# Two local attention layers as one written-out order of slots: the rotation's add on GpSimd, one long key buffer, shifted values by DMA

## The chip, the core and the metric

The kernel runs on one core of a Trainium2 chip. TensorE multiplies matrices into PSUM, VectorE and ScalarE work on SBUF and PSUM, GpSimd works on SBUF, and SyncE (SP) issues transfers. Each engine takes its instructions in order and waits for semaphores that the others raise. The metric is the device time of one execution in microseconds, lower being better.

## The reference, cut to what matters

A block with adaptive layer norm on x of shape (4, 1024, 128): attention over all tokens with 16 heads, then two local layers, whose result is gated and added. The change touches the local layers alone:

```python
for l in range(2):                                     # DEPTH
    q, k, v = split(shift_token(x) @ wqkv[l], 3)       # 8 heads of 64 each
    q, k = rotary_xpos(l2norm(q) * qs, l2norm(k) * ks) # q*cos*scale + rotate_half(q)*sin*scale; k likewise / scale
    # windows of 64 queries see their own 64 keys and the 64 before them, masked to j <= i <= j + 64
    o = softmax(8 * q @ k.T + mask) @ v
    x = x + o @ wo[l]
    h = layernorm(shift_token(x)) * lg + lb
    a, g = split(h @ w1[l] + b1[l], 2)                 # 341 columns each
    x = x + (a * gelu(g)) @ w2[l] + b2[l]
```

## The kernel before, in words

Up to some 807 us the program prepares its inputs, runs the attention over all tokens and finishes it (`finish_attention_phase`; its `inverse` L861 and L864, its `context` product on GpSimd L803 and its scaling L874 come up below). What follows is `transformer_phase`.

It works on tiles of 128 tokens, 64 in all (2 layers, 4 batches, 8 tiles), and on chunks of 512 tokens (4 tiles), 16 in all. A tile goes through: projection of queries and keys (L1214, into the one buffer `ps_qk`) and of values (L1163, `ps_vo`); squares on ScalarE (L1342), their sums on VectorE (L1483), clipping (L1487), logarithm and exponential on ScalarE (L1297, L1301) and three small Newton steps on VectorE (L1442 to L1447) for the inverse norms; unit vectors (L1452); cosine products (L1538, two) and sine products (L1545, four) on GpSimd and their add on VectorE (L1475); eight turns on TensorE (L1151, `ps_turn`), evicted to `q_t` and `k_t` by ScalarE (L1291, L1292); masks as a product with the identity (L1172) and 32 similarity products on top of them (L1181, `ps_sim`); maximum and subtraction on VectorE (L1463, L1467), exponentials on ScalarE (L1349); turns of the probabilities (L1193, `ps_turn` again), eviction (L1324), products with the values (L1228, L1230, `ps_sim` again), division (L1494, L1499), turns of the heads (L1205, `ps_vo` again), eviction (L1334). A window's keys are its own 64 and the 64 before, so the later half of a tile's keys is copied for the next tile (L1317). Values are evicted three times, once as they are (`v_aug`, L1310) and twice into the buffer `v_mix`, which has the halves one window later (L1311, L1312).

A chunk goes, all through the one PSUM buffer `ps_mid`, through: output projection (L1108), add (L1375, L1378), centring (L1113), square and copy, variance (L1118), root by logarithm and exponential, four norm steps on VectorE (L1395 to L1404; the first, third and fourth read SBUF through both inputs), scale (L1265), three gate products (L1127), each evicted (L1273), GELU between two table loads (L1281 to L1283), three linear products (L1136), each multiplied into `hidden` on VectorE (L1411), down projection (L1141), add (L1417). Chunk inputs are shifted by one token by two copies (L1433).

The order on every engine is written by hand. A slot is one pass over the parts of `tensor_slot`, `scalar_slot`, `vector_slot` and `gpsimd_slot`; in slot s tile s is projected, tile s-1 rotated, s-2 compared, s-3 weighed and s-4 turned back, and a chunk's steps stand at sixteen quarter positions of four slots. `iterate` writes out slots 0 to 15, 32 to 39 and 64 to 71; slots 16 to 31 and 40 to 63 are two hardware loops over eight slots. VectorE's queue holds the rotation's add of tile s-1 ahead of the norm sum of tile s.

## Time and profile before

| | us |
|---|---|
| median of three runs (lowest, highest) | 1694.36 (1692.63, 1695.75) |
| the profiled execution | 1690.39 |
| its span, first to last instruction | 1688.6 |
| TensorE busy in the span | 1465.1 (87%) |
| VectorE busy | 1298.1 (77%) |
| ScalarE busy | 1215.4 (72%) |
| GpSimd busy | 424.4 (25%) |

Busy TensorE time counts pipelined products from start to modelled end, so it is not a measure of how full the array is.

### The profile page before, as it was taken

Reading aid. Unit: us, or ns where it says so; the run is one execution under the profiler, and the core shown is the slowest. Engines: PE = TensorE matmul, PEld = TensorE weight load, DVE = VectorE, ACT = ScalarE, POOL = GpSimd, SP = SyncE. Lnnn points to the kernel's source line nnn. Section 1 sums busy time; section 2 is a strip of 40 time slices with the busy share of each in tenths; the row PEclk is TensorE's granted clock in tenths of the full one; section 3 lists DMA queues with packets and bytes.
Section 4 is the critical chain, followed back from the end, with each engine's and each line's share of the span. In section 5 each row is a group of like instructions: output and inputs, shape, how many; then the busy total and the mean of one; then the engine's idle time right before and its main releaser. Section 6 shows DMA issues by size and latency. Waiting matters only on the chain. (4 is left out here: it accounts for less than half of the span.)

```text
span 1688.6 us, 30976 instructions
## 1 busy us (share of the span) xinstructions
PE 1465.1 (87%) x10846; PEld 612.5 (36%) x10846; DVE 1298.1 (77%) x1633; ACT 1215.4 (72%) x2149; POOL 424.4 (25%) x604
## 2 busy tenths in 40 slices
PE   6679999999899999966678999888999988989875
PEld 4212222222122222212345555455555544545542
DVE  4579999999899999906467887777878776877752
ACT  4428888888788888877457767777676776667742
POOL 3312000000000000002344344343443443334410
PEclk9859999999999999998789999999999999999996
DMA  3951111111111110012000000000000000000001
GB/s 113 277 162 33 33 33 33 33 33 33 33 33 33 36 36 14 20 42 71 1 1 1 1 2 1 1 0 0 1 2 1 1 2 2 1 2 1 1 13 37
DMA packets 37522, 49.55 MB, mean 29 GB/s; under 512 B 7779, under 2 KB 19213, under 8 KB 37261
## 3 DMA queue, kind: packets, MB, share of 16 engines
q1 hardware_dynamic: 37389, 47.74, 9.8%
q8 instruction: 89, 1.46, 0.4%
q14 instruction: 44, 0.36, 0.1%
HBM read 24.26 MB, written 23.07 MB: 28 GB/s over the span
## 5 line engine op out<-in xcount | busy, mean ns | idle before, releaser
L608 DVE TENSOR_REDUCE row_max<-ps_max 128x1 f32<-128x1024 f32 x512 | 603.0, 1219 | 40.1 <-PE ps_max L643 35.6
L580 ACT ACTIVATE probs<-ps_score 128x512 f32<-128x512 f32 x1024 | 528.8, 603 | 91.4 <-PE ps_score L670 91.2
L643 PE MATMUL ps_max<-k_stack,q_stack 48*128 48x512 bf16 x1024 | 352.5, 400 | 12.3 <-PEq L82 7.8
L670 PE MATMUL ps_score<-q_stack,k_stack 51*128 51x512 bf16 x1024 | 310.9, 386 | 36.3 <-ACT probs L580 24.7
L1538 POOL TENSOR_TENSOR turned<-unit,table 128x512 f32<-128x512 f32 x128 | 160.3, 1274 | 485.3 <-DVE unit L1452 485.3
L684 PE MATMUL ps_out<-probs,v_slots 128*16 128x512 f32 x2048 | 274.6, 603 | 0.0
L670 PEld LDWEIGHTS ps_score<-q_stack,k_stack 51*128 51x128 bf16 x1024 | 76.4, 94 | 365.7 <-ACT probs L580 320.0
L1475 DVE TENSOR_TENSOR turned<-turned,turn_sin 128x1024 f32<-128x1024 f32 x64 | 78.4, 1225 | 134.5 <-POOL turn_sin L1545 134.5
L1545 POOL TENSOR_TENSOR turn_sin<-unit,table 128x256 f32<-128x256 f32 x256 | 178.0, 730 | 0.0
L504 POOL TENSOR_TENSOR max_parts<-zeros,row_max 128x16 bf16<-128x16 f32 x32 | 7.4, 231 | 583.3 <-DVE row_max L608 583.3
L1214 PE MATMUL ps_qk<-wqkv,shifted 128*128 128x512 f32 x256 | 123.8, 607 | 4.2 <-DVE unit L1452 4.2
L643 PEld LDWEIGHTS ps_max<-k_stack,q_stack 48*128 48x128 bf16 x1024 | 75.1, 94 | 108.3 <-DVE row_max L608 97.4
L1151 PE MATMUL ps_turn<-identity,turned 128*128 128x128 f32 x512 | 79.9, 306 | 32.0 <-DVE turned L1475 24.9
L1228 PE MATMUL ps_sim<-v_mix,probs_t 128*64 128x65 f32 x1024 | 75.3, 227 | 31.3 <-ACT probs_t L1324 31.0
L1291 ACT ACTIVATE q_t<-ps_turn 128x512 f32<-128x512 f32 x64 | 37.9, 593 | 87.4 <-PE ps_turn L1151 86.9
L1228 PEld LDWEIGHTS ps_sim<-v_mix,probs_t 128*64 128x64 f32 x1024 | 66.1, 140 | 80.9 <-ACT probs_t L1324 44.5
L1342 ACT ACTIVATE f_squares<-ps_qk 128x1024 f32<-128x1024 f32 x64 | 65.7, 1026 | 40.2 <-PE ps_qk L1214 40.2
L1483 DVE TENSOR_REDUCE norms<-f_squares 128x16 f32<-128x1024 f32 x64 | 77.6, 1213 | 9.1 <-ACT f_squares L1342 8.6
L1463 DVE TENSOR_REDUCE top<-ps_sim 128x8 f32<-128x1024 f32 x64 | 77.9, 1217 | 6.8 <-PE ps_sim L1181 6.3
L1151 PEld LDWEIGHTS ps_turn<-identity,turned 128*128 128x128 f32 x512 | 62.8, 155 | 51.1 <-DVE turned L1475 42.0
L1324 ACT ACTIVATE probs_t<-ps_turn 128x1024 f32<-128x1024 f32 x64 | 65.7, 1026 | 21.2 <-PE ps_turn L1193 20.9
L1452 DVE TENSOR_TENSOR unit<-ps_qk,inv_norm 128x1024 f32<-128x1024 f32 x64 | 78.3, 1224 | 2.6
(162 smaller groups left out, 2238.0 us busy)
## 6 DMA issues: line engine op xcount, KB each, us to landing
part_rows<-qk_parts SPq DMA_DIRECT2D x48, 256.0 KB, 6.4
head_rows<-head_out SPq DMA_DIRECT2D x32, 256.0 KB, 2.1
q_stack<-part_rows SPq DMA_DIRECT2D x32, 192.0 KB, 3.6
k_stack<-part_rows SPq DMA_DIRECT2D x32, 192.0 KB, 4.3
x_tok<-in_L_attn_x_dram SPq DMA_DIRECT2D x8, 256.0 KB, 3.2
q_stack<-max_rows SPq DMA_DIRECT2D x128, 3.0 KB
numer<-head_rows SPq DMA_DIRECT2D x4, 512.0 KB, 5.0
denom<-head_rows SPq DMA_DIRECT2D x4, 512.0 KB, 6.5
```

Of the source, the lines that this page charges most:

```text
L580: nc.scalar.activation(probs[:, n % RING, h], ps_score[slot % BANKS][:, :], ACT.Exp, scale=ATT_SCALE).then_inc(bank_read, 1)
L608: nc.vector.tensor_reduce(row_max[:, c, q, h:h + 1], ps_max[k % 2][:, :, :].rearrange("p a k -> p (a k)"), AX.X, ALU.max).then_inc(max_tak ...
L643: mm = nc.tensor.matmul(ps_max[k % 2][:, half, :], t["q_stack"][rows, 2 * j + pair, q * P:(q + 1) * P], t["k_stack"][rows, 2 * j + pair, h ...
L670: nc.tensor.matmul(ps_score[slot % BANKS][:, :], t["k_stack"][rows, 2 * j + pair, k * P:(k + 1) * P], t["q_stack"][rows, 2 * j + pair, c * ...
L684: mm = nc.tensor.matmul(ps_out[32 * h:32 * h + VW, :], t["v_slots"][:, j, k, h, :], probs[:, n % RING, h], start=(k == 0), stop=(k == KT - 1))
L1151: mm = nc.tensor.transpose(ps_turn[:, k * P:(k + 1) * P], turned[:, i % 2, k * P:(k + 1) * P], t["identity"][:, :])
L1214: mm = nc.tensor.matmul(ps_qk[:, w * INNER:(w + 1) * INNER], own, wqkv[:, tile_layer, w * INNER:(w + 1) * INNER], start=True, stop=True)
L1228: nc.tensor.matmul(out[0:64], probs_t[:, i % 2, h, 0:64], v_mix[:, i, h, :], start=True, stop=True)
L1452: nc.vector.tensor_tensor(unit[:, i % 2, :].rearrange("p (h d) -> p h d", d=LD), ps_qk[:, :].rearrange("p (h d) -> p h d", d=LD), guess.re ...
L1475: nc.vector.tensor_tensor(turned[:, i % 2, :], turned[:, i % 2, :], turn_sin[:, :], ALU.add).then_inc(rotated, 1)
L1538: nc.gpsimd.tensor_tensor(a_out[:, w], x[:, w], tab(0)[:, w].broadcast_to((P, LH, LD)), ALU.mult).then_inc(rope_step, 1)
L1545: nc.gpsimd.tensor_tensor(b_out[:, w, :, d:d + LD // 2], x[:, w, :, e:e + LD // 2], tab(1)[:, w, :, d:d + LD // 2].broadcast_to((P, LH, LD ...
```

## The change

All slots are written out, from -1 to 71; the loops are gone. Chunk steps hang on the slot's number: `chunk(s, 8)` is the chunk c with s = 4c + 8. The rotation's add goes to GpSimd, and its products become one for the cosines and two for the sines. Keys go to one buffer of 64 + 1024 columns, so a window reads 128 neighbouring columns and no copy is needed. Values are evicted once, and SP issues two transfers inside SBUF per tile that write `v_mix`; both buffers are rings of five. Masks are four products of 64 rows, one for each quarter of the array that the similarity products use. The heads' division is one product over both banks instead of two. GELU stands behind the third gate's eviction. Steps not shown keep their instructions.

```diff
+LAYER = TILES // DEPTH
+V_RING = 5
...
-        k_t = sb("k_t", [P, 2, 4, P + WINDOW])
-        v_aug = sb("v_aug", [P, TPB, LH, LD + 1])
-        v_mix = sb("v_mix", [P, TPB, LH, LD + 1])
+        k_t = sb("k_t", [P, 4, WINDOW + N])
+        v_aug = sb("v_aug", [P, V_RING, LH, LD + 1])
+        v_mix = sb("v_mix", [P, V_RING, LH, LD + 1])
...
-        def iterate(engine, part):
-            def eight(it, tile_layer, chunk_layer):
-                for sigma in range(TPB):
...
-            eight(0, 0, None)
-            eight(1, 0, 0)
-            with engine.Fori(2, B) as it:
-                eight(it, 0, 0)
-            eight(B, 1, 0)
-            with engine.Fori(B + 1, 2 * B) as it:
-                eight(it, 1, 1)
-            eight(2 * B, None, 1)
...
+        SLOTS = range(-1, TILES + 8)
+        TAIL = TILES + 1
...
+            for n in range(TILES):
+                i, ahead = n % V_RING, (n + 1) % V_RING
+                sp.wait_ge(v_kept, n + 1)
+                after(sp, values_done, n + 2 - V_RING)
+                after(sp, v_mixed[n % 2], 32 * (n // 2))
+                for dst, src in ((v_mix[0:64, ahead], v_aug[64:P, i]), (v_mix[64:P, i], v_aug[0:64, i])):
+                    sp.dma_start(dst, src).then_inc(v_mixed[n % 2], 16)
...
+            def similarity(n):
+                i = n % TPB
+                pe.wait_ge(turn_kept, n + 1)
                 after(pe, heads_ready, n - 1)
-                mask = masks[:, 0 if i == 0 else 1, :]
-                for bank in range(2):
-                    nc.tensor.matmul(ps_sim[:, bank, :], t["identity_bf"][:, :],
-                                     mask.rearrange("p (a k) -> p a k", a=1).broadcast_to((P, 4, P)),
-                                     start=True, stop=False, skip_group_check=True)
+                for win in range(2):
+                    for bank in range(2):
+                        at = slice(64 * bank, 64 * bank + 64)
+                        mask = masks[at, 1 if i == 0 and win == 0 else 0, :]
+                        nc.tensor.matmul(ps_sim[64 * win:64 * win + 64, bank, :], t["identity_bf"][at, at],
+                                         mask.rearrange("p (a k) -> p a k", a=1).broadcast_to((64, 4, P)),
+                                         start=True, stop=False, skip_group_check=True)
...
+                        first = P * i + WINDOW * win
                         mm = nc.tensor.matmul(ps_sim[64 * win:64 * win + 64, h % 2, (h // 2) * P:(h // 2 + 1) * P],
-                                              q_t[rows, i % 2, h // 2, 64 * win:64 * win + 64], keys,
+                                              q_t[at, n % 2, h // 2, 64 * win:64 * win + 64],
+                                              k_t[at, h // 2, first:first + P],
                                               start=False, stop=True, skip_group_check=True)
...
+            def keep_v(n):
+                act.wait_ge(v_done, n + 1)
+                after(act, values_done, n + 2 - V_RING)
+                nc.scalar.activation(v_aug[:, n % V_RING, :, 0:LD], ps_vo[:, :].rearrange("p (h d) -> p h d", h=LH),
+                                     ACT.Copy).then_inc(v_kept, 1)
...
+            def keep_qk(n):
+                i = n % TPB
+                act.wait_ge(turn_done, n + 1)
+                after(act, sim_done, n - 1)
+                src = ps_turn[:, :].rearrange("p (w a k) -> p w a k", w=2, a=4)
+                nc.scalar.activation(k_t[:, :, WINDOW + P * i:WINDOW + P * (i + 1)], src[:, 1], ACT.Copy)
+                nc.scalar.activation(q_t[:, n % 2], src[:, 0], ACT.Copy).then_inc(turn_kept, 1)
...
+        @block.tensor
+            for s in SLOTS:
+                if tile(s, 3) is not None:
+                    turn_probs(tile(s, 3))
+                if chunk(s, 10) is not None:
+                    linear(chunk(s, 10), 0)
+                if tile(s, 2) is not None:
+                    similarity(tile(s, 2))
+                if chunk(s, 8) is not None:
+                    centre(chunk(s, 8))
+                if chunk(s, 11) is not None:
+                    linear(chunk(s, 11), 2)
+                if tile(s, 0) is not None:
+                    project_qk(tile(s, 0))
+                if chunk(s, 11) is not None:
+                    project_down(chunk(s, 11))
+                if chunk(s, 10) is not None:
+                    linear(chunk(s, 10), 1)
+                if chunk(s, 8) is not None:
+                    variance(chunk(s, 8))
+                if chunk(s, 9) is not None:
+                    gate(chunk(s, 9), 0)
+                if tile(s, 4) is not None:
+                    turn_heads(tile(s, 4))
+                if tile(s, 3) is not None:
+                    weigh_values(tile(s, 3))
+                if chunk(s, 9) is not None:
+                    gate(chunk(s, 9), 1)
+                if tile(s, 1) is not None:
+                    turn_qk(tile(s, 1))
+                if chunk(s, 9) is not None:
+                    gate(chunk(s, 9), 2)
+                if tile(s, -1) is not None:
+                    project_v(tile(s, -1))
+                if chunk(s, 7) is not None:
+                    project_out(chunk(s, 7))
+                if s > TAIL:
+                    turn_rows(s - TAIL - 1)
...
+        @block.scalar
+            for s in SLOTS:
+                if tile(s, 3) is not None:
+                    keep_probs(tile(s, 3))
+                if tile(s, 0) is not None:
+                    keep_v(tile(s, 0))
+                if chunk(s, 8) is not None:
+                    square_mid(chunk(s, 8))
+                if chunk(s, 9) is not None:
+                    scale_mid(chunk(s, 9))
+                if tile(s, 0) is not None:
+                    square_qk(tile(s, 0))
+                if tile(s, 2) is not None:
+                    exponentials(tile(s, 2))
+                if chunk(s, 9) is not None:
+                    keep_gate(chunk(s, 9), 0)
+                if tile(s, 4) is not None:
+                    keep_heads(tile(s, 4))
+                if tile(s, 0) is not None:
+                    invert_norms(tile(s, 0))
+                if chunk(s, 9) is not None:
+                    keep_gate(chunk(s, 9), 1)
+                if chunk(s, 8) is not None:
+                    root_mid(chunk(s, 8))
+                if tile(s, 1) is not None:
+                    keep_qk(tile(s, 1))
+                if chunk(s, 9) is not None:
+                    keep_gate(chunk(s, 9), 2)
+                    gelu(chunk(s, 9))
+                if s > TAIL:
+                    keep_rows(s - TAIL - 1)
...
+        @block.vector
+            for s in SLOTS:
+                if chunk(s, 11) is not None:
+                    gated_hidden(chunk(s, 11), 2)
+                if chunk(s, -1) is not None:
+                    shift(chunk(s, -1))
+                if chunk(s, 9) is not None:
+                    norm_mid(chunk(s, 9))
+                if chunk(s, 10) is not None:
+                    gated_hidden(chunk(s, 10), 0)
+                if chunk(s, 8) is not None:
+                    keep_centred(chunk(s, 8))
+                if tile(s, 2) is not None:
+                    shift_sims(tile(s, 2))
+                if tile(s, 0) is not None:
+                    sum_norms(tile(s, 0))
+                if chunk(s, 11) is not None:
+                    add_down(chunk(s, 11))
+                if tile(s, 3) is not None:
+                    divide_heads(tile(s, 3))
+                if tile(s, 0) is not None:
+                    unit_qk(tile(s, 0))
+                if chunk(s, 10) is not None:
+                    gated_hidden(chunk(s, 10), 1)
+                if chunk(s, 7) is not None:
+                    add_out(chunk(s, 7))
+                if s >= TAIL:
+                    add_gated(s - TAIL)
...
+            def rope(n):
...
+                pool.wait_ge(unit_ready, n + 1)
...
-                for w in range(2):
-                    nc.gpsimd.tensor_tensor(a_out[:, w], x[:, w], tab(0)[:, w].broadcast_to((P, LH, LD)), ALU.mult
...
+                nc.gpsimd.tensor_tensor(a_out, x, cos.broadcast_to((P, 2, LH, LD)), ALU.mult).then_inc(rope_step, 1)
                 after(pool, rotated, n)
                 for half in range(2):
                     d, e = half * LD // 2, (1 - half) * LD // 2
-                    for w in range(2):
-                        nc.gpsimd.tensor_tensor(b_out[:, w, :, d:d + LD // 2], x[:, w, :, e:e + LD // 2],
-                                                tab(1)[:, w, :, d:d + LD // 2].broadcast_to((P, LH, LD // 2)),
-                                                ALU.mult).then_inc(rope_step, 1)
-        @block.gpsimd
-        def _(pool):
-            iterate(pool, lambda *a: gpsimd_slot(pool, *a))
+                    nc.gpsimd.tensor_tensor(b_out[:, :, :, d:d + LD // 2], x[:, :, :, e:e + LD // 2],
+                                            sin[:, :, :, d:d + LD // 2].broadcast_to((P, 2, LH, LD // 2)),
+                                            ALU.mult).then_inc(rope_step, 1)
+                pool.wait_ge(rope_step, 3 * n + 3)
+                nc.gpsimd.tensor_tensor(turned[:, n % 2, :], turned[:, n % 2, :], turn_sin[:, :], ALU.add
+                                        ).then_inc(rotated, 1)
+            for n in range(TILES):
+                rope(n)
```

## Rows read from the trace of the kernel before

**Rows 1.** Busy times by stretch (us; then us and count per engine; clock).
```profile
1109.40:1309.90 200.50, 182.93 (x1592) 106.44 (x1592) 156.25 (x251) 145.52 (x237) 83.86 (x96) 0.97 0.00 1
```

**Rows 2.** One slot: VectorE, GpSimd, ScalarE (start, us, line, [idle <-releaser]).
```profile
862.02 1.22 DVE L1452 TENSOR_TENSOR unit<-ps_qk,inv_norm 128x1024 f32<-128x1024 f32 x1
...
863.33 2.51 POOL L1538 TENSOR_TENSOR turned<-unit,table 128x512 f32<-128x512 f32 x2 [6.70 <-DVE unit L1452]
865.78 2.79 POOL L1545 TENSOR_TENSOR turn_sin<-unit,table 128x256 f32<-128x256 f32 x4
868.61 1.23 DVE L1475 TENSOR_TENSOR turned<-turned,turn_sin 128x1024 f32<-128x1024 f32 x1 [2.97 <-POOL turn_sin L1545]
...
871.02 0.60 ACT L1291 ACTIVATE q_t<-ps_turn 128x512 f32<-128x512 f32 x1 [2.95 <-PE ps_turn L1151]
...
871.99 0.22 ACT L1297 ACTIVATE log_norm<-clipped 128x16 f32<-128x16 f32 x1
...
872.58 0.17 DVE L1442 SCALAR_TENSOR_TENSOR norms<-inv_norm 128x16 f32<-128x16 f32 x1 [0.51 <-ACT inv_norm L1301]
...
873.21 1.22 DVE L1452 TENSOR_TENSOR unit<-ps_qk,inv_norm 128x1024 f32<-128x1024 f32 x1
```

**Rows 3.** The same slot's timeline on TensorE.
```profile
862.82 1.09 PE L1193 MATMUL ps_turn<-identity,f_probs 128*128 128x128 f32 x8
863.75 0.60 PE L1205 MATMUL ps_vo<-identity,heads 128*128 128x128 f32 x4
864.18 1.88 PE L1214 MATMUL ps_qk<-wqkv,shifted 128*128 128x512 f32 x4
865.99 0.27 PE L1228 MATMUL ps_sim<-v_mix,probs_t 128*64 128x65 f32 x1
...
866.93 0.22 PE L1230 MATMUL ps_sim<-v_aug,probs_t 128*64 128x65 f32 x1
...
869.89 1.09 PE L1151 MATMUL ps_turn<-identity,turned 128*128 128x128 f32 x8 [2.74 <-DVE turned L1475]
...
872.21 0.59 PE L1172 MATMUL ps_sim<-masks,identity_bf 128*128 128x512 bf16 x2 [0.37 <-ACT k_t L1292]
872.74 1.10 PE L1181 MATMUL ps_sim<-k_t,q_t 64*64 64x128 f32 x32
```

**Rows 4.** Line L1281, GELU (min/median/max ns, first, last start).
```profile
L1281 ACT ACT_TABLE_LOAD  x16: 1283/1283/1283, 922.4 to 1667.6; - x16
L1281 ACT ACTIVATE hidden<-hidden x16: 1056/1058/1063, 923.7 to 1668.9; 128x1024 f32<-128x1024 f32 x16
```

**Rows 5.** Waits of TensorE, local layers (total us, times, longest).
```profile
PE ps_turn L1151 <- issue: 6.4, 2, 3.3
```

**Rows 6.** The timeline on TensorE, at 828 and at 1604 us.
```profile
828.12 1.12 PE L1214 MATMUL ps_qk<-wqkv,shifted 128*128 128x512 f32 x2
...
1604.54 3.60 PE L1108 MATMUL ps_mid<-heads_t,wout 128*128 128x512 f32 x8
```

**Rows 7.** Groups by line, local layers (count, busy us, mean ns).
```profile
L1404 DVE TENSOR_TENSOR mid_c<-mid_c,mid_sq 128x512 f32<-128x512 f32 x16 | 11.1, 692 | 0.5
L1433 DVE COPY shifted<-xa 64x512 f32<-64x512 f32 (+1 forms) x16 | 6.7, 417 | 0.1
```

**Rows 8.** Transfers (KB each, us to landing).
```profile
denom<-head_rows SPq DMA_DIRECT2D x4, 512.0 KB, 6.5
```

**Rows 9.** VectorE and GpSimd ahead of the local layers; line L874.
```profile
763.06 0.69 DVE L864 SCALAR_TENSOR_TENSOR inverse<-inv_step,inverse 128x512 f32<-128x512 f32 x1
...
763.83 1.64 POOL L803 TENSOR_TENSOR context<-numer,inverse 128x512 f32<-128x512 f32 x1 [10.06 <-DVE inverse L864]
764.39 1.63 DVE L864 SCALAR_TENSOR_TENSOR inverse<-inv_step,inverse 128x512 f32<-128x512 f32 x1
...
766.10 1.26 POOL L803 TENSOR_TENSOR context<-numer,inverse 128x512 f32<-128x512 f32 x1 [0.63 <-DVE inverse L864]
...
L874 DVE TENSOR_SCALAR xa<-c_normed,mod x8: 546/994/998, 777.0 to 802.8; 128x512 f32<-128x512 f32 x8
```

More of the change, by code:

```diff
@@ L906, in after @@
         engine.wait_ge(sem, count)
-def at_most(count, last):
-    return min(count, last) if isinstance(count, int) else count
 def transformer_phase(nc, t, out):
@@ L981, in transformer_phase @@
         v_kept = sem("f_v_kept")
+        v_mixed = [sem(f"v_mixed{i}") for i in range(2)]
         top_ready = sem("top_ready")
@@ new lines, in project_out, with centre @@
+            def project_out(c):
+                l = place(c)[0]
+                pe.wait_ge(heads_kept, TPC * c + TPC)
+                after(pe, x_out, c)
+                for k in range(4):
+                    mm = nc.tensor.matmul(ps_mid[:, :], wout[:, l, k, :], heads_t[:, k, :],
+                                          start=(k == 0), stop=(k == 3))
+                mm.then_inc(out_projected, 1)
+            def centre(c):
+                pe.wait_ge(mid_ready, c + 1)
+                nc.tensor.matmul(ps_mid[:, :], t["center"][:, :], x_mid[:, c % 2, 0:CH], start=True, stop=True
+                                 ).then_inc(mid_centred, 1)
```

650 lines of the change are left out of this document (259 added, 391 removed).

## The prediction

> **What bounds the kernel now.** I read the page first, then busy times by stretch, then one tile slot engine by engine. Everything the diff touches lies behind 807 us. In a settled stretch of the local layers [rows 1] the reader is to see that no engine is full: TensorE is busy 182.93 of 200.50 us, VectorE 156.25, ScalarE 145.52, GpSimd 83.86, at a granted clock of 0.97; so a ring of waits sets the pace, and I price TensorE at its full 2.4 GHz. A slot without chunk work shows the ring [rows 2]: the unit vectors of one tile begin at 862.02, those of the next at 873.21, 11.19 us later. In between: two cosine products on GpSimd (2.51), four sine products (2.79, to 868.57), the rotation's add on VectorE at 868.61, which had waited 2.97 us, then the norm sum of the next tile, which stands behind that add in VectorE's queue, then, behind two evictions of the turned tile on ScalarE (the first at 871.02), logarithm at 871.99, exponential, three Newton steps from 872.58, next unit. TensorE's rows of the same slot [rows 3] show it waiting 2.74 us for that add. With chunk work the slots grow: the GELU table loads run from 922.4 to 1667.6 in 16 repeats [rows 4], 49.7 us per chunk of four slots. That mean holds two stalls of 3.3 us and what hangs on them, in which TensorE waited for no engine, only for its own instructions [rows 5].
>
> **The change, step by step.** Two points frame the sum: tile 2's query/key projection starts at 828.12, the output projection of chunk 14 ends at 1604.54 + 3.60 = 1608.1 [rows 6]. Before 828 little changes: the first rings are empty. From 1608 to the span's end (80.5 us) one chunk's chain runs in the same order with the same instructions, so I keep it. The 780.0 us between are recomputed.
>
> Prices: big TensorE groups come as passes of 0.43 (eight in 3.60 with a drain of 0.16 [rows 6]), so one 512-column product takes 0.86, query/key 1.72, down projection 2.57, output projection 3.43. Eight turns take 0.93 to the next start (862.82 to 863.75), four 0.43, the 32 similarity products 1.03, the values 1.1 (865.99 to 866.93 and its pass) [rows 3]. ScalarE takes 0.6 for 512 elements a partition, 0.5 to its next start, and 1.06 for 1024 [rows 2, 4]; VectorE 0.69 and 1.22, a shift copy 0.42 [rows 2, 7]; logarithm and exponential of the norms 0.5, the Newton steps 0.63 [rows 2].
>
> *Masks.* Two products of 128 rows took 0.53 to the next start; now four of 64 rows go to the four quarters of the array. The nearest row is the similarity group, 32 products of 64x64 in 1.10 us: one 128-column turn takes 0.12, so serially 3.7, hence about three run at once [rows 3]. I take 0.3. Bounds: 0.25, and 0.86 if they ran one after the other.
>
> *Values and keys.* Three evictions of the values become one and the key copy goes; on ScalarE these lay beside the ring, so I count them only where its queue sets a slot. On SP only the next transfers stand behind a waiting one. The two transfers per tile are issued one slot before their tile plus three, some 36 us ahead of the reader; the slowest kind of transfer here takes 6.5 us to land [rows 8]. Nothing; uncovered it would be 6.5 once per tile.
>
> *Rotation.* GpSimd's 512-element product is 1.27, the 256-element one 0.73 (a pair in 2.51, four in 2.79) [rows 2]: 0.54 per 256 elements and 0.18 fixed. So cosines in one go 2.35, two sine products 1.27 each, the add 2.35, less overlap, plus the wait for its own products: 7.4 us per tile (bounds: 7.1; 7.8 from twice the 1.26 product of contiguous operands, rows 9). VectorE loses the 1.23 add. The wait before GpSimd's add has only the next tile's rotation queued behind it, which waits for its unit anyway. The tile's turn now comes 7.4 us after its unit, but VectorE's norm sum no longer queues behind it.
>
> *What is late next.* Now GpSimd runs while VectorE goes on, which never happened before with operations that both read SBUF through two inputs or copy in SBUF: VectorE used to wait for the last sine product. One place ahead of the local layers has it [rows 9]: a GpSimd product at 763.83 takes 1.64 instead of 1.26, and VectorE's operation of two SBUF operands that starts inside it, at 764.39, takes 1.63 instead of 0.69 and ends 0.55 after GpSimd. The one-input scaling there shows 0.55 at its shortest and 0.99 in the median. So an operation that comes second is held. The Newton steps are such operations too, but in all four slots below they start (at 6.1 or later) when the earlier tile's rotation is over (3.4 to 6.1).
>
> The Trainium skill says the same for all such pairs ("SBUF — State Buffer", Who interferes with whom): the second instruction blocks fully until the first is done; the trace agrees with 1.63 against 0.69. It does not say who goes next when GpSimd's queue is never empty, and no row here shows it.
>
> I take turn and turn about, the fair reading of a request that has waited longest. The bounds are no hold at all and a hold until GpSimd's queue drains.
>
> *Four slots of a chunk*, each as the chain that ends last, from one query/key projection to the next (waits between engines 0.05):
> Slot A (centre, variance): square 0.6 and centred copy 0.7, max and subtraction 2.45 (to 3.95), exponentials 1.05, heads 0.5, norm root 0.45, root of the variance 1.2, two evictions 1.08 (to 8.25), turn probabilities 0.93, masks and similarity 1.34: 10.6. Its unit ends at 8.1, when GpSimd starts.
> Slot B (gates, GELU): the norm steps begin at 8.02 of slot A: 0.68 and 0.74; the third (0.69, two SBUF inputs) waits for the cosines (8.6 to 10.8), 0.7; the fourth for a sine product, ends at 13.15, 2.5 into slot B. Behind it on VectorE stand the tile's maximum and subtraction, behind these the exponentials on ScalarE and, behind those, gate 0. Max and subtraction to 4.9, exponentials 6.0, gate 0 kept 6.6, gate 1 7.56, turn 8.5, gate 2 9.4, values' projection 10.3, turn 11.2, linear 0 12.1, masks and similarity: 13.4. Unheld the norm steps end at 0.3 and the slot takes 11.3. GELU (two loads of 1.28, 1.06 for its wide part [rows 4], 0.6 for the rest) blocks ScalarE until 1.1 into slot C.
> Slot C (linear 0, 1): probabilities and values kept to 2.7, heads turned, values to 4.4, turn 5.4, evictions behind the norm root to 6.7, turn 7.7, similarity 9.1, linear 2 9.9.
> Slot D (linear 2, down, output): gated product to 0.94; two shift copies of 0.42, each held by a sine product, to 3.35; max and subtraction 5.8; values 6.9, turn 7.9, projection 8.7, output 12.2, turn 13.1, similarity 14.45, centring: 15.3. Unheld: 1.72 + 2.57 + 0.43 + 1.08 + 0.93 + 0.87 + 3.43 + 0.93 + 1.34 + 0.86 = 14.15.
> Sum: 10.6 + 13.4 + 9.9 + 15.3 = 49.25 held in turn, 45.95 unheld (10.6 + 11.3 + 9.9 + 14.15).
>
> *Slots without chunk work.* Rotation 7.4 + 0.1, clipping held to its end 0.2, division 0.9 ahead of the Newton steps 0.6, unit 1.2: 10.4 (unheld 9.6, two slots then being unit 7.15, rotation 7.4, turn 1.1, evictions 1.1, turn 0.93, similarity 1.34).
>
> *Sum.* 828.1 + 5 x 10.4 = 880.1; slot 7, D without linear 2 and down, 13.9: 894.0; slots A, B, C 33.9, thirteen chunks of 49.25: 1568.2; output projection ends 12.35 later: 1580.5. That is 27.6 ahead of 1608.1. Span 1688.6 - 27.6 = 1661; the profiled execution takes 1.8 more than its span (1690.39), so 1663, and the runs' median of 1694.36 lies 4 above the profiled one: 1667. The two loop stalls are in the old 780.0 and not in the new: only two such waits stand in the trace, none in slots 0 to 15, which are written out today as all are in the new kernel; should written-out code stall too, each costs 3.3.
>
> **Rivals.**
> *No hold.* 876 + 13.9 + 31.85 + 13 x 45.95 + 11.2: 1530, 78 ahead, 1616. For it: VectorE's operations may find the gap between two short GpSimd products. Against: the held rows.
> *Slower: GpSimd keeps the port until its queue drains.* Place: third norm step in slot B and shift copies in slot D. VectorE's third step then waits for cosines and both sines, the fourth for the add (slot B 17.0); the second copy waits for the add (slot D 17.6): chunk 55.1. 894 + 37.5 + 13 x 55.1 + 14.7 = 1662.5, 54 behind 1608: 1749. It decides once holds cost over 5.4 us per chunk (45.95 against (1608.1 - 12.4 - 928) / 13 = 51.4). For it: GpSimd's second product of a pair starts before the first ends (2.51 for two of 1.27). Against: VectorE's request is older.
> *Masks one after the other, or a missed queue wait of 0.55 per slot*: 2.2 per chunk, +31: 1698. Against: similarity's 1.10.
>
> **How the numbers follow.** Forecast 0.50, no hold 0.20, queue kept 0.22, masks or a missed wait 0.08. The forecast's own range is 1640 to 1692 (one us per chunk either way is 14, and rotation's bounds). A measurement of this kernel tells 0.2% (3.4 us) from no change. Faster: 0.20 and 0.40 of the forecast: 0.60; same: 0.04 of it and 0.01: 0.05; slower: the rest, 0.35. Range 1607 to 1748: it takes in no hold and reaches just to the kept queue.
>
> **What would show it.** Right: GpSimd near 7.4 us per tile; the third and fourth norm steps and the shift copies stretched from 0.69 and 0.42 to 1 to 2 us; table loads 49 us apart; no TensorE wait for its own instructions at loop edges; value transfers never waited for. Wrong: these operations at their old length (then 46 per chunk), or stretched past 3 us (then 55); GpSimd above 9 per tile; the mask group above 0.8.

## The result, and the profile after

The changed kernel takes 1653.76 us (median of four runs, 1648.9 to 1655.98) against 1693.49 of the kernel before: a ratio of 0.9767, interval 0.975 to 0.9783. The forecast was 1667. The profiled execution took 1655.98, its span is 1654.1.

Busy times of the settled stretch come first (us; us and count for TensorE, its weight loads, VectorE, ScalarE, GpSimd; granted clock, DMA share, GB/s), the row that answers to [rows 1]:

```profile
1109.40:1309.90 200.50, 179.78 (x1672) 106.38 (x1666) 154.22 (x221) 126.45 (x195) 124.93 (x67) 1.00 0.10 23
```

GpSimd went from 83.86 to 124.93 us, ScalarE from 145.52 to 126.45. VectorE lost sixteen adds of 1.23 us and is only 2 us less busy: the stretch holds 4% more chunks (49.05 us each for 50.94), and something else on it grew. The granted clock is 1.00 where it was 0.97; what that is worth comes with e8.

A slot without chunk work, the answer to [rows 2] (start, us, engine, line, operation, [idle before <- releaser]):

```profile
859.14 2.36 POOL L1539 TENSOR_TENSOR turned<-turned,turn_sin 128x1024 f32<-128x1024 f32 x1
860.49 1.04 DVE L1380 TENSOR_SCALAR clipped<-norms 128x16 f32<-128x16 f32 x1
...
861.57 0.22 ACT L1253 ACTIVATE log_norm<-clipped 128x16 f32<-128x16 f32 x1 [0.93 <-DVE clipped L1380]
...
862.90 1.23 DVE L1396 TENSOR_TENSOR unit<-ps_qk,inv_norm 128x1024 f32<-128x1024 f32 x1
...
864.21 2.36 POOL L1531 TENSOR_TENSOR turned<-unit,table 128x1024 f32<-128x1024 f32 x1 [2.71 <-DVE unit L1396]
...
866.53 2.50 POOL L1535 TENSOR_TENSOR turn_sin<-unit,table 128x512 f32<-128x512 f32 x2
...
869.11 2.36 POOL L1539 TENSOR_TENSOR turned<-turned,turn_sin 128x1024 f32<-128x1024 f32 x1
```

One add of GpSimd starts 9.97 us after the other, where the ring of before took 11.19. A clipping of 16 elements, started at 860.49, ends 0.03 behind GpSimd's add; the logarithm waits for it. An operation is called held here where its row covers a wait for the other engine's operation besides its own work.

Now slot B, in which the norm steps meet the rotation:

```profile
898.25 2.74 POOL L1531 TENSOR_TENSOR turned<-unit,table 128x1024 f32<-128x1024 f32 x1 [6.57 <-DVE unit L1396]
...
899.53 2.01 DVE L1453 SCALAR_TENSOR_TENSOR mid_sq<-mid_h,mid_sq 128x512 f32<-128x512 f32 x1
...
900.94 3.39 POOL L1535 TENSOR_TENSOR turn_sin<-unit,table 128x512 f32<-128x512 f32 x2
...
901.57 1.64 DVE L1456 TENSOR_TENSOR mid_c<-mid_c,mid_sq 128x512 f32<-128x512 f32 x1
...
903.25 0.81 ACT L1301 ACTIVATE mid_h<-mid_c,ln_b,ln_g 128x512 f32<-128x512 f32 x1 [2.12 <-DVE mid_c L1456]
...
904.12 1.13 PE L1168 MATMUL ps_mid<-mid_h,w 128*128 128x512 f32 x2 [1.41 <-ACT mid_h L1301]
```

The third norm step ends 0.55 after the cosine product, and the fourth 0.55 after the first sine product, which is under way when it starts; both sines together take 3.39 where 2.50 is their own length, so GpSimd waits as well. ScalarE and then TensorE wait for the end of that chain. Slot D shows the same with the two shift copies (0.42 each in [rows 7]):

```profile
924.90 2.19 DVE L1371 COPY shifted<-xa 64x512 f32<-64x512 f32 x2
925.35 1.45 POOL L1535 TENSOR_TENSOR turn_sin<-unit,table 128x512 f32<-128x512 f32 x1
926.88 2.42 POOL L1539 TENSOR_TENSOR turned<-turned,turn_sin 128x1024 f32<-128x1024 f32 x1
```

By groups over 900 to 1540 us (count, busy us, mean ns | idle):

```profile
L1453 DVE SCALAR_TENSOR_TENSOR mid_sq<-mid_h,mid_sq 128x512 f32<-128x512 f32 x14 | 28.2, 2014 | 0.5
L1456 DVE TENSOR_TENSOR mid_c<-mid_c,mid_sq 128x512 f32<-128x512 f32 x14 | 22.9, 1637 | 0.5
L1371 DVE COPY shifted<-xa 64x512 f32<-64x512 f32 x10 | 10.9, 1089 | 0.1
L1450 DVE SCALAR_TENSOR_TENSOR mid_h<-ps_mid,mid_h 128x512 f32<-128x512 f32 x13 | 9.0, 692 | 0.4
```

The second norm step (L1450), of the same size but with one input in PSUM, keeps its 0.69. The GELU table loads (min, median and max ns, first and last start) answer to [rows 4]: (1632.1 - 911.1) / 15 = 48.1 us per chunk, 49.7 before.

```profile
L1315 ACT ACT_TABLE_LOAD  x16: 1283/1283/1283, 911.1 to 1632.1; - x16
```

Tile 2's projection and the output projection of chunk 14 answer to [rows 6]:

```profile
826.97 1.98 PE L1073 MATMUL ps_qk<-wqkv,shifted 128*128 128x512 f32 x4
...
1568.54 3.60 PE L1147 MATMUL ps_mid<-heads_t,wout 128*128 128x512 f32 x8
```

Of TensorE's waits between 826 and 1597 us, none of which is for its own instructions as in [rows 5], two rows matter below:

```profile
PE ps_mid L1168 <- ACT mid_h L1301: 20.6, 15, 1.6
...
PE ps_sim L1126 <- DMA v_mix<-v_aug: 0.7, 2, 0.4
```

### The profile page after: what moved, and what is told of

The parts are those of the page before. It is cut to its first block and busy times, and to the rows that moved or that the text cites. A ratio compares the mean times of both kernels' runs of the same rounds, so it can differ in the third digit from the quotient of the medians.

```text
span 1654.1 us, 30523 instructions
## 1 busy us (share of the span) xinstructions
PE 1431.1 (87%) x10974; PEld 604.1 (37%) x10974; DVE 1278.8 (77%) x1505; ACT 1122.8 (68%) x1957; POOL 569.4 (34%) x476
## 5 line engine op out<-in xcount | busy, mean ns | idle before, releaser
L1531 POOL TENSOR_TENSOR turned<-unit,table 128x1024 f32<-128x1024 f32 x64 | 156.5, 2445 | 301.1 <-DVE unit L1396 301.1
L1535 POOL TENSOR_TENSOR turn_sin<-unit,table 128x512 f32<-128x512 f32 x128 | 175.0, 1388 | 0.0
L1539 POOL TENSOR_TENSOR turned<-turned,turn_sin 128x1024 f32<-128x1024 f32 x64 | 151.8, 2371 | 5.0
L1073 PE MATMUL ps_qk<-wqkv,shifted 128*128 128x512 f32 x256 | 127.5, 621 | 4.2 <-DVE unit L1396 4.2
L1462 DVE SCALAR_TENSOR_TENSOR hidden<-ps_mid,b,hidden 128x512 f32<-128x512 f32 (+1 forms) x48 | 35.8, 747 | 102.5 <-ACT hidden L1316 72.6
L1271 ACT ACTIVATE f_probs<-f_probs 128x1024 f32<-128x1024 f32 x64 | 67.8, 1060 | 65.2 <-DVE f_probs L1409 65.2
L1112 PE MATMUL ps_turn<-identity,f_probs 128*128 128x128 f32 x512 | 67.3, 274 | 26.0 <-ACT q_t L1266 26.0
L1405 DVE TENSOR_REDUCE top<-ps_sim 128x8 f32<-128x1024 f32 x64 | 77.9, 1217 | 10.4 <-PE ps_sim L1100 10.0
L1168 PE MATMUL ps_mid<-mid_h,w 128*128 128x512 f32 (+1 forms) x96 | 56.3, 669 | 34.0 <-ACT mid_h L1301 25.3
L1112 PEld LDWEIGHTS ps_turn<-identity,f_probs 128*128 128x128 f32 x512 | 57.3, 141 | 68.4 <-issue 68.4
```

Of the source, the lines that this page charges most:

```text
L1073: mm = nc.tensor.matmul(ps_qk[:, w * INNER:(w + 1) * INNER], own_rows(n), wqkv[:, n // LAYER, w * INNER:(w + 1) * INNER], start=True, stop ...
L1112: mm = nc.tensor.transpose(ps_turn[:, h * P:(h + 1) * P], probs[:, n % 2, h, :], t["identity"][:, :])
L1405: nc.vector.tensor_reduce(top[:, n % 2, :].rearrange("p (h a) -> p h a", a=2), sims, AX.X, ALU.max).then_inc(top_ready, 1)
L1531: nc.gpsimd.tensor_tensor(a_out, x, cos.broadcast_to((P, 2, LH, LD)), ALU.mult).then_inc(rope_step, 1)
L1535: nc.gpsimd.tensor_tensor(b_out[:, :, :, d:d + LD // 2], x[:, :, :, e:e + LD // 2], sin[:, :, :, d:d + LD // 2].broadcast_to((P, 2, LH, LD ...
L1539: nc.gpsimd.tensor_tensor(turned[:, n % 2, :], turned[:, n % 2, :], turn_sin[:, :], ALU.add).then_inc(rotated, 1)
```

## Experiments

Slot lengths are times from one query/key projection to the next; A to D are means over 13 chunks, "free" is the mean of slots 4 to 6, the last without chunk work. Ratios are to the kernel before, run beside each. Slots and chunks are read from the one profiled execution of each kernel.

| kernel | free | A | B | C | D | chunk | ratio (interval) |
|---|---|---|---|---|---|---|---|
| changed | 9.96 | 10.55 | 13.36 | 9.98 | 15.17 | 49.05 | 0.9767 (0.9750 to 0.9783) |
| e1, norm steps in PSUM | 9.98 | 10.55 | 11.36 | 9.98 | 15.16 | 47.05 | 0.9623 (0.9598 to 0.9647) |
| e2, shift on ScalarE | 10.2 | 10.54 | 13.33 | 9.98 | 14.28 | 48.14 | 0.9721 (0.9705 to 0.9737) |
| e3, both | 9.96 | 10.55 | 11.35 | 9.98 | 14.28 | 46.16 | 0.9563 (0.9547 to 0.9579) |
| e4, short products | 10.66 | 10.54 | 12.86 | 10.16 | 14.35 | 47.91 | 0.9722 (0.9705 to 0.9739) |
| e5, add on VectorE | 10.10 | 12.18 | 12.80 | 10.44 | 16.32 | 51.73 | 0.9996 (0.9984 to 1.0009) |
| e6, masks whole | 10.0 | 10.80 | 13.36 | 10.04 | 15.10 | 49.29 | 0.9779 (0.9760 to 0.9797) |
| e7, values on ScalarE | 9.98 | 11.02 | 13.36 | 11.26 | 15.22 | 50.85 | 0.9919 (0.9901 to 0.9937) |
| e8, before, loops written out | - | - | - | - | - | 49.73 | 0.9912 (0.9894 to 0.9930) |
| e9, both, no clipping | 9.41 | 10.57 | 11.35 | 9.98 | 14.28 | 46.18 | 0.9523 (0.9507 to 0.9539) |
| e10, gates together | 9.98 | 10.54 | 15.19 | 10.49 | 18.45 | 54.67 | 1.0218 (1.0201 to 1.0236) |
| e11, add behind the sum | 10.26 | 11.37 | 13.97 | 11.75 | 16.06 | 53.15 | 1.0140 (1.0123 to 1.0157) |
| e12, gates together, no holds | 9.96 | 10.55 | 13.55 | 10.50 | 14.28 | 48.88 | 0.9767 (0.9745 to 0.9790) |

The kernel before has 50.94 per chunk, two loop edges among them.

### The two holds taken away: e1, e2, e3

```diff
-  ...scalar_tensor_tensor(out=mid_h[:, :], in0=ps_mid[:, :], scalar=EPS, in1=mid_h[:, :], ...)
+  ...scalar_tensor_tensor(out=ps_mid[:, :], in0=ps_mid[:, :], scalar=EPS, in1=mid_h[:, :], ...)
-  ...scalar_tensor_tensor(out=mid_sq[:, :], in0=mid_h[:, :], scalar=1.5, in1=mid_sq[:, :], ...)
+  ...scalar_tensor_tensor(out=ps_mid[:, :], in0=ps_mid[:, :], scalar=1.5, in1=mid_sq[:, :], ...)
-  ...tensor_tensor(mid_c[:, :], mid_c[:, :], mid_sq[:, :], ALU.mult)
+  ...tensor_tensor(mid_c[:, :], mid_c[:, :], ps_mid[:, :], ALU.mult)
```

> The second and third norm steps of the changed kernel leave their results in PSUM, so that the third and fourth step each have only one input in SBUF. Everything else, GpSimd's work included, is the same. Theory (a VectorE operation with two SBUF inputs is held by a GpSimd operation, turn and turn about): third step 2.01 -> about 0.7, fourth 1.64 -> about 0.7, slot B 13.34 -> about 11.2, chunk 49.0 -> about 46.9; 14 chunks meet a rotation there, so about -29 us, 1625. Rival 1 (the steps are long, but another wait ends slot B anyway): steps 0.7, slot B above 12.8, time within 8 us of 1653.8. Rival 2 (GpSimd slows any VectorE operation that touches SBUF in proportion, not by turns): the steps stay above 1.2, less than 12 us gained.

The groups of e1 over the same 640 us:

```profile
L1453 DVE SCALAR_TENSOR_TENSOR ps_mid<-ps_mid,mid_sq 128x512 f32<-128x512 f32 x13 | 9.1, 699 | 0.4
L1456 DVE TENSOR_TENSOR mid_c<-mid_c,ps_mid 128x512 f32<-128x512 f32 x13 | 8.9, 686 | 0.4
L1535 POOL TENSOR_TENSOR turn_sin<-unit,table 128x512 f32<-128x512 f32 x110 | 139.7, 1292 | 0.0
```

Same operations, same elements, same place in the queue, beside the same cosine and sine products: 2.01 and 1.64 became 0.70 and 0.69 once one of the two inputs lay in PSUM, and the sine products shrank too (1.41 to 1.29 in the mean). The fourth step still writes SBUF, so it is the input that counts. Slot B lost 2.00, no other slot moved. That settles that the steps were held because of where their inputs lie, and rules out both rivals. The Trainium skill says so as well ("SBUF — State Buffer", Who interferes with whom): an operation of VectorE with at most one SBUF input, outside its two-port modes, does not contend with GpSimd.

```diff
-  nc.vector.tensor_copy(shifted[lo:lo + 64, c % 2, :], src[...])      # VectorE, ahead of slot D's maximum
+  nc.scalar.activation(shifted[lo:lo + 64, c % 2, :], src[...], ACT.Copy)   # ScalarE, behind square_qk
```

> The two shift copies of a chunk are moved from VectorE to ScalarE, behind the square of the query/key sums in the slot ahead of the chunk; the waits go with them. Theory: 2 x 1.09 of held copies go out of VectorE's queue ahead of the maximum of slot D, and about 1.1 of copies on ScalarE lie in its wait for the subtraction: slot D 15.17 -> about 14.1, about -15 us, 1639. Rival 1 (the shift copies lie beside TensorE's linear and down products and end no wait): within 4 us of 1653.8. Rival 2 (ScalarE's queue is what slot D waits for next): slot D the same or up to 1.1 longer, 1654 to 1669.

> Norm steps through PSUM and shift copies on ScalarE together. Theory (the two holds lie in different slots and add up): chunk 49.0 -> about 45.9, 14 chunks, about -44 us, 1610; of the held operations only the clipping of 16 elements (up to 1.16) is left. Rival (behind both stands one wait, such as GpSimd's rotation, that sets the slots as soon as one is gone): at most the larger of the two gains alone.

In e2 each copy takes 0.62 on ScalarE and slot D falls by 0.89; ScalarE's queue takes nothing back. In e3 the two add up: 2.89 less per chunk, 46.16, and a ratio of 0.9563. The norm steps of e3:

```profile
899.48 0.70 DVE L1455 SCALAR_TENSOR_TENSOR ps_mid<-ps_mid,mid_sq 128x512 f32<-128x512 f32 x1
900.21 0.69 DVE L1458 TENSOR_TENSOR mid_c<-mid_c,ps_mid 128x512 f32<-128x512 f32 x1
```

and its settled stretch, columns as at the top:

```profile
1109.40:1309.90 200.50, 188.79 (x1746) 112.92 (x1747) 148.23 (x227) 134.56 (x210) 125.75 (x69) 1.00 0.10 24
```

TensorE, the engine closest to full, is busy for 9 us more of it and VectorE for 6 less. e3 beats both kernels and leaves nothing out: 1613.99 us, 0.979 of the changed one (0.9563 / 0.9767).

### Who goes next: e4

```diff
-  nc.gpsimd.tensor_tensor(a_out, x, cos...)                      # one product of 1024
+  for w in range(2): for at in (heads 0 to 3, heads 4 to 7):     # four of 256; each sine product in two of 256
+      nc.gpsimd.tensor_tensor(a_out[:, w, at], x[:, w, at], cos[:, w]...)
```

> The changed kernel with GpSimd's cosine product cut in four of 256 elements a partition, and each sine product in two of 256: the same elements, in pieces of about 0.72 us; GpSimd then takes about 0.18 x 5 = 0.9 us more per tile. Theory (turn and turn about, a held operation waits for the one GpSimd operation in progress): the third norm step 2.01 -> about 1.1 to 1.4, the fourth 1.64 -> 1.1 to 1.4, the shift copies 1.09 -> 0.8; slots without chunk work 0.9 longer (5 of them), chunk 0.6 to 1.2 shorter: -5 to -12 us. Rival 1 (GpSimd keeps its place for a run of its instructions): the third step stays at 2.0 or above, time +5 to +25 us. Rival 2 (both go slower side by side): steps unchanged, +5 to +15 us.

Groups of e4:

```profile
L1453 DVE SCALAR_TENSOR_TENSOR mid_sq<-mid_h,mid_sq 128x512 f32<-128x512 f32 x14 | 14.9, 1065 | 0.5
L1456 DVE TENSOR_TENSOR mid_c<-mid_c,mid_sq 128x512 f32<-128x512 f32 x14 | 15.4, 1101 | 0.5
L1371 DVE COPY shifted<-xa 64x512 f32<-64x512 f32 x10 | 6.7, 666 | 0.1
```

GpSimd's queue held the same elements without a gap, yet the steps fell from 2.01 and 1.64 to about 1.1: a held operation waits for the one GpSimd operation in progress, not for the queue. Slots without chunk work grew by 0.7, for five short operations more, and the chunk shrank by 1.14.

### Parts undone (e5 and e11, e6, e7), another order (e10 and e12), loops written out (e8)

The add back on VectorE, ahead of the norm sum (e5) and behind it (e11):

```diff
-  nc.gpsimd.tensor_tensor(turned[:, n % 2, :], turned[:, n % 2, :], turn_sin[:, :], ALU.add)
+  nc.vector.tensor_tensor(turned[:, n % 2, :], turned[:, n % 2, :], turn_sin[:, :], ALU.add)
```

> One part undone: the rotation's add goes back to VectorE, ahead of the next tile's norm sum, where it stood before; GpSimd keeps the three products. Against the changed kernel (0.977 of before). Theory (what counts in a slot is the chain of holds and evictions; the add fits on VectorE behind the subtraction, and GpSimd is then done 2.4 us sooner, so that the clipping is no longer held): slots without chunk work 9.96 -> about 10.1, chunk 49.0 -> 48.5 to 49.5, time within -8 to +8 us of 1654. Rival (taking the add out of VectorE's queue is what made the kernel faster): slots without chunk work 11 or more, chunk 50 or more, +15 to +25 us.

This missed: I expected no difference and it took the whole gain back, 2.68 per chunk, though slots without chunk work are 10.1 as expected. Slot A of one chunk of e5 (VectorE's rows, then ScalarE's, then TensorE's):

```profile
1048.63 1.22 DVE L1385 TENSOR_TENSOR turned<-turned,turn_sin 128x1024 f32<-128x1024 f32 x1
1049.77 1.21 DVE L1376 TENSOR_REDUCE norms<-f_squares 128x16 f32<-128x1024 f32 x1
...
1051.22 0.21 ACT L1253 ACTIVATE log_norm<-clipped 128x16 f32<-128x16 f32 x1 [0.93 <-DVE clipped L1380]
...
1051.68 0.67 ACT L1292 ACTIVATE mid_sq<-ps_mid,eps_col 128x512 f32<-128x512 f32 x1
...
1054.13 1.06 PE L1112 MATMUL ps_turn<-identity,f_probs 128*128 128x128 f32 x8 [2.23 <-ACT q_t L1266]
```

and of the changed kernel, in the same order:

```profile
1041.15 1.21 DVE L1376 TENSOR_REDUCE norms<-f_squares 128x16 f32<-128x1024 f32 x1
...
1042.71 0.21 ACT L1253 ACTIVATE log_norm<-clipped 128x16 f32<-128x16 f32 x1
...
1043.16 0.67 ACT L1292 ACTIVATE mid_sq<-ps_mid,eps_col 128x512 f32<-128x512 f32 x1
...
1045.61 1.06 PE L1112 MATMUL ps_turn<-identity,f_probs 128*128 128x128 f32 x8 [1.19 <-ACT q_t L1266]
```

With the add ahead of it, the norm sum starts 1.1 behind the subtraction's end and not right at it; the norm's logarithm comes later, and behind that in ScalarE's queue stand the variance's logarithm and both evictions. TensorE then waits 2.23 for the query eviction, not 1.19. That is what slot A pays: in the chunks of e5 whose clock stays at 1.00, as in this one, A takes 11.58 (+1.03) and B 13.40. The 12.18 and 12.80 of the table are means that hold chunks with the clock at half for part of slots A and B, where A takes up to 13.20 and B as much less; the chunk is 51.7 in either. In slot D the down projection's addition comes later behind both, and the output projection with it (+1.15). I had looked only at the unit's own chain.

> The rotation's add on VectorE, as in the run that undid this part (ratio 0.9996, slot A 12.18, B 12.80, C 10.44, D 16.32), but behind the next tile's norm sum and clipping in place of ahead of the sum. Theory (what that run lost, it lost because the norm sum stood behind the add, and behind the sum the norm's logarithm, and behind that on ScalarE's queue the variance's logarithm and the evictions): slot A about -1.2, slot C -0.3, slots without chunk work 10.1 -> 9.0 to 9.5; slot D stays (the down projection's addition stands behind both in either order); ratio to before 0.982 to 0.990. Rival (VectorE's 1.23 us of work itself is what it lost, wherever it stands): slot A above 11.8, ratio above 0.996.

Little of it held. Where the clock stays at 1.00, slot A fell by 0.53 of the 1.2 (11.58 to 11.05) and slot D, which was to stay, by 0.26; slots without chunk work took 10.26, where 9.0 to 9.5 were expected. The rotated tile is ready 1.3 later for its turn (the add starts 5.21 into slot A, in e5 3.88), and slots B and C grew by 0.46 and 1.32. In six of the thirteen chunks slot B has a stretch at half clock besides, and these take 0.9 more. So the time, if not slot A, is the rival's: VectorE's 1.23 has to stand somewhere. In either order the add stands ahead of one of two chains that end a slot, the norm sum's or the turn's. On GpSimd it stands ahead of neither, and I take that to be what moving it is worth.

The masks as two products of 128 rows (e6):

> One part undone: the masks are again two products of 128 rows in place of four of 64 rows (the mask array is laid out for that). Theory (four quarter products run side by side: 0.24 us to the next start against 0.53 of before, and the group is on TensorE's chain in each of a chunk's four slots, but not in slots without chunk work, which the rotation paces): slot A, B, C and D each +0.25 to 0.3, chunk +1.0 to 1.2, about +15 us on the changed kernel, ratio to before about 0.986. Rival (the masks lie in TensorE's wait for the evicted keys): within 4 us, ratio 0.977.

The theory fell, the rival is right: 0.24 per chunk, not 1.0 to 1.2, and slot A alone has it. The similarity does start 0.29 later behind the group (0.53 and 0.24), but the slots' chains do not all run through it: slot B's begins with the norm steps, which hang on the unit of slot A, and slot C's on ScalarE with the GELU's last table load. In slot D the copies, 0.93 in the mean in place of 1.09, gave it back. The rival of the prediction that priced the masks at 2.2 per chunk, with 0.55 on every slot, was by that probably priced too high as well; no run puts them one after the other.

The second copy of the values by two more evictions on ScalarE (e7):

```diff
+  nc.scalar.activation(v_mix[0:64, (n + 1) % V_RING, :, 0:LD], src[64:P], ACT.Copy)
+  nc.scalar.activation(v_mix[64:P, n % V_RING, :, 0:LD], src[0:64], ACT.Copy)
```

> One part undone: the second copy of the values is made by two more evictions of 64 partitions on ScalarE, behind the first, in place of the two transfers. Theory (transfers cost the ring nothing, ScalarE's queue does: 1.0 to 1.2 us more ahead of the squares): slot A +1.0 (the centred square is behind them), slot C +1.0, slot B and slots without chunk work 0 to 0.2; chunk +2.0 to 2.5, about +28 us, ratio to before about 0.993. Rival 1 (these evictions lie in ScalarE's waits, as the prediction counts them): within 4 us, ratio 0.977. Rival 2 (the transfers cost something now, by holding SBUF or by landing late): faster than the changed kernel.

```profile
924.93 0.59 ACT L1234 ACTIVATE v_aug<-ps_vo 128x512 f32<-128x512 f32 x1
925.53 0.59 ACT L1237 ACTIVATE v_mix<-ps_vo 64x512 f32<-64x512 f32 x1
926.14 0.59 ACT L1238 ACTIVATE v_mix<-ps_vo 64x512 f32<-64x512 f32 x1
```

The theory holds with a smaller size: 1.21 us more of evictions ahead of the squares cost slot C 1.28 and slot A 0.47, 1.80 per chunk. So the transfers are worth 1.5% of before, and TensorE's waits for them come to the 0.7 us above.

The three gates in a row (e10), and the same without holds (e12). The expectation of e10 calls this a part undone, and it is none: the kernel before too has its gates in three different quarters of a slot (`GATE` is `(5, 6, 7)`), with the tile's work between them. It shows what another order costs the changed kernel.

```diff
   gate(chunk(s, 9), 0)
+  gate(chunk(s, 9), 1)
+  gate(chunk(s, 9), 2)          # ahead of turn_heads; keep_gate 0 to 2 ahead of exponentials
...
-  gate(chunk(s, 9), 1)          # ahead of turn_qk
...
-  gate(chunk(s, 9), 2)          # ahead of project_v
```

> One part undone: the three gate products and their evictions stand together (TensorE behind the query/key projection, ScalarE ahead of the exponentials) in place of being spread between the tile's work; the GELU stays where it is. Theory (TensorE stands still for two evictions of 0.6 to 0.7 in slot B, and the tile's exponentials and head evictions come behind the gates, so that the GELU begins about 1 us later): chunk 49.0 -> 49.7 to 50.5, +10 to +22 us, ratio to before 0.983 to 0.990. Rival 1 (the evictions between spread gates cost as much, slot B is set by the held norm steps at its start alone): within 4 us, 0.977. Rival 2 (gates together end sooner and free slot B): faster than the changed kernel.

The sign was right, the size far off: 5.6 per chunk, where 0.7 to 1.5 were expected. Slot B has 1.8 of it, slot D 3.3 that I had not thought of. A slot D of e10 on GpSimd, VectorE and TensorE:

```profile
925.47 2.49 POOL L1530 TENSOR_TENSOR turn_sin<-unit,table 128x512 f32<-128x512 f32 x2
928.04 2.41 POOL L1534 TENSOR_TENSOR turned<-turned,turn_sin 128x1024 f32<-128x1024 f32 x1
...
926.87 3.87 DVE L1366 COPY shifted<-xa 64x512 f32<-64x512 f32 x2
...
933.40 0.24 PE L1126 MATMUL ps_sim<-v_mix,probs_t 128*64 128x65 f32 x1 [2.50 <-DVE f_probs L1404]
```

and the busy times right behind (columns as at the top, the clock before the last two):

```profile
933.00:938.00 5.00, 4.60 (x43) 3.69 (x44) 4.78 (x11) 3.04 (x6) 0.00 (x0) 0.66 0.01 2
```

The rotation had come into another step with the copies: the first waits for the second sine product and the second for the whole add, 3.87 for the pair in place of 2.19. TensorE stands still for 2.50 us, and behind that its granted clock is 0.66 in the mean of five us. The pair's own growth is 1.68; the lower clock can cost up to 1.7 more (an estimate: 0.34 of the five us). Together they would fill the 3.3.

> The gates together, as in the run that undid that part (ratio 1.0218; slot A 10.54, B 15.19, C 10.49, D 18.45; there the pair of shift copies took 3.87 us, in step with the sine product and the add), with the norm steps through PSUM and the shift copies on ScalarE. Theory (the gates' own price is that of slot B; slot D lost to the second copy, which now met GpSimd's add, and to what hung on it): slot B about 13.2, slot D 14.2 to 14.6, chunk 48.0 to 48.9, 2 to 2.5 above both edits alone (46.2); ratio to before 0.970 to 0.978. Rival (slot D lost to the gates themselves, by late exponentials and values, or to TensorE's lower clock): slot D 16 or more, chunk above 50, ratio above 0.985.

Slot D is back at 14.28 and the clock at 1.00; slot B keeps 13.55, a little over the 13.2 expected. So slot D was not lost to late exponentials and values. How its 3.3 divide between the copies and the clock is not shown, since e12 takes away both. Spread gates are worth 2.7 per chunk without holds (48.88 against e3's 46.16) and 5.6 with them.

The kernel before with its two loops written out (`for it in range(2, B)` in place of the loop instruction):

> The kernel before with the two loops of its local layers written out, nothing else. Two slots of before take 21.34 and 20.93 where their like take 14.49. Theory (both are the loops' edges): all slots of that kind 14.5, -13 us, ratio to before 0.992. Rival 1 (only TensorE's own 3.3 us of each goes, as the prediction has it): -7 us, 0.996. Rival 2 (written-out code has waits for instructions of its own elsewhere): within 3 us, or slower.

All slots of that kind take 14.49, and the row of [rows 5] is gone from the waits. The theory is right: 0.9912 of before, some 15 us, twice what TensorE's own two waits show. The two slots themselves lose 13.3 of it. How the rest of an edge's price divides is not shown: the rings have to fill again, and in the slot of 21.34 the granted clock was 0.84 in the mean.

The run also shows what TensorE's clock costs the kernel before. Slot C of two of its chunks, columns as at the top:

```profile
967.63:981.43 13.80, 11.87 (x101) 7.47 (x100) 9.81 (x16) 11.52 (x17) 6.91 (x8) 0.88 0.01 1
1017.84:1030.51 12.67, 10.48 (x101) 6.13 (x100) 9.49 (x16) 11.54 (x17) 6.67 (x8) 1.00 0.00 0
```

Slot C takes 12.67 in the six chunks in which the clock stays at 1.00 (2.4 GHz), and 13.8 to 14.0 in the eight in which it stands at half (1.2 GHz) for part of the slot: 9.8 us more together. The profiled execution of the kernel before has the same 9.8 in its slots C. The changed kernel has no stretch at half clock between 827 and 1597 us; why it has none, no run shows. A chunk of e8 at full clock takes 49.08, one of the changed kernel 49.05. So of the 24.5 us by which the profiled executions of before and after differ over the thirteen chunks, the loop edges have 13.3 and the clock, by this estimate, 9.8; another 10.2 lie in slots 2 to 6 (59.28 and 49.12, at a granted clock of 0.88 and 1.00). What the rebuild saves beyond this in a chunk, its own two holds take again (2.89 in e3).

### What is left in e3: e9

On top of e3 the clipping is left out; the logarithm and the second Newton step read the norm sums themselves.

```diff
-  nc.vector.tensor_scalar(clipped[:, n % 2, :], norms[:, n % 2, :], 1e-24, None, ALU.max)
```

> Norm steps through PSUM and shift copies on ScalarE, and the clipping of the 16 norm sums at 1e-24 is left out (it changes only a norm of zero); the logarithm and the second Newton step read the sums themselves. Theory (in slots without chunk work the clipping, held until GpSimd's add is over, is what paces the ring: unit, rotation 7.3, clipping, logarithm, unit, 9.96): these slots become about 9.2, the Newton steps then waiting for the add instead; chunk 46.2 -> 45.2 to 45.9; together -8 to -17 us on the 0.956 of both edits, ratio to before 0.947 to 0.952. Rival (the rotation's own length and the Newton steps behind it pace these slots as before, and in chunk slots the clipping lies beside other work): within 4 us of both edits, 0.956.

Slots without chunk work fell from 9.96 to about 9.4; the chunk stayed (46.18). The clipping's hold paces only the former, and the rival is nearer: 0.4% by the ratios, under 2 us in the slots that can be seen.

## Why the prediction was right

*The held operations* are the core of it, and e1 to e4 bear it out: which operations are held, by what, and that turns alternate. Slot by slot the forecast was 10.6, 13.4, 9.9, 15.3 held (measured 10.55, 13.36, 9.98, 15.17) and 11.3 and 14.15 for B and D unheld (11.35, 14.28 in e3). The four held slots add up to 49.2, where the sum used 49.25.

*The rivals.* "No hold" was worked out as 1616; e3, which takes the two holds away, takes 1613.99 (0.9563 of the runs beside it; 1620 on the 1694.36 of the forecast). "GpSimd keeps the port" asked for 17.0 and 17.6 in slots B and D; e4 shows why it does not happen. e10 reached 18.45 in slot D without it, by meeting a longer operation and at a lower clock.

*Rotation on GpSimd:* 7.4 per tile forecast; 7.26 where nothing is held (864.21 to 871.47), 7.6 in the mean of the groups. *Masks* at 0.3: 0.24. *Values* at nothing: 0.7 us of waits in all. *Loops:* no such wait after, and e8 gives them their price.

*Where the 13 us lie.* The span came out 6.9 under the forecast:
- tile 2 starts at 826.97, 1.15 before the 828.12 kept from before; with the order of before it varies more than that (823.67 in e8).
- slots 2 to 6 took 49.1, not 52.0 (-2.9); slot 2 took 9.1, the later ones 9.96 to 10.12. I set the division of the heads, 0.9, in a row with the Newton steps. From GpSimd's end to the next unit it is 1.40, not 1.7: the division lies beside the logarithm and the exponential on ScalarE. The rotation has another 0.2.
- slot 7 took 14.07 (+0.2), and from there to tile 63 it was 671.5, not 674.2 (-2.6: 49.05 for 49.25).
- the output projection of chunk 14 ends 10.4 after tile 63's projection, not 12.35 (-1.9). That slot has no next chunk to shift, and I had left its held copies in.
- the tail took 82.0, not 80.5 (+1.5); I did not look for the cause.

The other 6 are the step from span to median: I added the 4 us by which before's runs lay above its profiled one; this kernel's median lies 2.2 below its own.

*Luck.* The sum prices TensorE at its full clock, and no row says why it should rise from the 0.97 of before. It did. Had the stretches at half clock stayed, the chunks would by the slots C of e8 have taken some 10 us more, an estimate.

*What was not in it.* I gave no part a value of its own. Undone one at a time, the add takes back the whole gain (2.3%), the values 1.5%, the masks nothing that can be told; the loops written out, alone, give the kernel before 0.9%. These do not add up to 2.3%, since each moves the rest against the rotation, and the two holds, which before did not exist, cost 2.0% (0.9767 against e3's 0.9563). No run undoes the long key buffer, the single division, the merged products of the rotation or the new order of the slots, so what each of these is worth is open.

## What to carry to other kernels

When work moves to GpSimd so that it runs beside VectorE, list VectorE's operations with two SBUF inputs and its SBUF copies in that time, and move one input to PSUM or the copy to ScalarE: three changed lines and a moved copy were worth nearly as much (2.0%) as the whole rebuild (2.3%). What a moved operation is worth is read from what stood behind it in its old queue, on the other engines too, not from its own chain. Before a gain is put down to an edit, compare stretches at the same granted clock: here some 10 of 40 us go with the clock, not with the work of a slot. After any such edit look again at which operations meet, since a shift by a few us can pair a short copy with a long product.

## What was not expected

- A clipping of 128x16, 0.17 by itself, is held like an operation of 128x512 (1.04 above, until GpSimd's add ends). The forecast had this in the slots without chunk work; without the clipping they take about 9.4 (e9).
- TensorE's granted clock is 1.00 in the settled stretch of the changed kernel and was 0.97 before, though TensorE is less busy (179.78 against 182.93 of 200.50 us). In the chunks of before, half clock falls into slot C and into the two slots with a loop edge (e8). In the slot of e10 shown above it fell to half behind a standstill of 2.50 us; over 900 to 1500 us e10 has 0.97 and e12, without that wait, 1.00.
- The pair of shift copies takes 2.19 or 3.87 us by the GpSimd operations that it happens to meet; nothing in its own code differs.
